# Shares stored beside the token rows and applied at the experts' output; a closing stage with 16 consecutive tokens a partition

**Profile.** How to read it: one execution, slowest core, us unless ns; L and a number is a source line. 1 busy time by engine, 2 the same in 40 slices (tenths; PEclk the granted TensorE clock), 3 DMA queues, 4 the chain that set the end, 5 groups by cost and what they waited for, 6 DMA issues and landing times.

```text
span 325.3 us, 7042 instructions
## 1 busy us (share of the span) xinstructions
PE 245.8 (76%) x2054; PEld 212.5 (65%) x2055; DVE 187.7 (58%) x598; ACT 123.1 (38%) x357; POOL 114.7 (35%) x149
## 2 busy tenths in 40 slices
PE   2869698979889898794543499999999999993000
PEld 1647376757666676573433499999999999992000
DVE  1324455847686676736447766665656666651790
ACT  2134546564665847451200232333333323320152
POOL 8000010202032121304100627777676767652251
PEclk9997957997999989859555599999999999999555
DMA  6650535454554564530050101111111111221821
GB/s 166 173 97 2 102 111 96 128 88 129 113 162 77 180 131 86 131 110 0 16 140 10 37 19 43 48 48 48 47 45 45 48 48 48 43 39 51 234 81 48
DMA packets 46154, 26.60 MB, mean 82 GB/s; under 512 B 20358, under 2 KB 40662, under 8 KB 46134
## 3 DMA queue, kind: packets, MB, share of 16 engines
q1 hardware_dynamic: 43638, 21.25, 26.8%
q0 software_dynamic: 2496, 5.12, 5.8%
HBM read 18.55 MB, written 7.80 MB: 81 GB/s over the span
## 4 chain that ended last, share of the span: by engine, by line
PE 59%; DVE 13%; DMA 11%; issue 8%; ACT 3%; POOL 2%; SPq 1%; ACTq 0%; POOLq 0%; DVEq 0%
PE bank L589 22%; PE bank L598 10%; DMA qk_t<-qk_dram 5%; PE bank L385 4%; PE bank L405 4%; PE bank L386 3%; DMA qk_dram<-qk_sb 3%; DVE x_all L1160 3%; PE bank L416 2%; PE bank L391 1%; PE bank L583 1%; PE bank L365 1%; DMA w_sb<-y_dram 1%; DVE least_score L817 1%; PE bank L471 1%
## 5 line engine op out<-in xcount | busy, mean ns | idle before, releaser
L1257 POOL DMA_INDIRECT y_dram<-y_sb,to_row x39 | 38.4, 986 | 29.6 <-DVE y_sb L1136 29.6
L1252 POOL DMA_INDIRECT xg<-x_dram,from_row x39 | 38.2, 979 | 28.9 <-DVE from_row L1067 17.3
L1130 DVE TENSOR_TENSOR inner<-gated,bank 128x512 f32<-128x512 f32 x39 | 26.8, 687 | 35.6 <-PE bank L589 35.6
L755 ACT ACTIVATE gated<-bank 128x512 f32<-128x512 f32 x39 | 23.3, 597 | 60.1 <-PE bank L589 60.1
L598 PE MATMUL bank<-w_sb,inner 128*128 x312 | 41.3, 275 | 0.6 <-DVE y_sb L1136 0.6
L589 PE MATMUL bank<-xg_t,above 128*128 128x128 f32 x320 | 40.8, 283 | 0.4 <-ACT xg_t L749 0.4
L589 PEld LDWEIGHTS bank<-xg_t,above 128*128 128x128 f32 x320 | 39.0, 199 | 0.7 <-DVE tied L1082 0.7
L659 ACT ACTIVATE e_sb<-bank,least_score 128x128 f32<-128x128 f32 x128 | 36.0, 386 | 7.6 <-DVE least_score L817 7.6
L598 PEld LDWEIGHTS bank<-w_sb,inner 128*128 128x128 f32 x312 | 37.9, 192 | 0.8 <-issue 0.8
L589 PE MATMUL bank<-xg_t,tied 128*128 128x128 f32 x304 | 37.1, 275 | 0.4 <-ACT xg_t L749 0.4
L589 PEld LDWEIGHTS bank<-xg_t,tied 128*128 128x128 f32 x304 | 35.5, 192 | 0.8 <-issue 0.8
(11 more groups left out here) (173 smaller groups left out, 406.2 us busy)
## 6 DMA issues: line engine op xcount, KB each, us to landing
qk_dram<-qk_sb SPq DMA_DIRECT2D x8, 256.0 KB, 2.1
qk_t<-qk_dram SPq DMA_DIRECT2D x16, 128.0 KB, 3.5
w_sb<-in_L_ffn_w1s SPq DMA_DIRECT2D x8, 256.0 KB, 2.8
w_sb<-in_L_ffn_w3s SPq DMA_DIRECT2D x8, 256.0 KB, 3.0
w_sb<-in_L_ffn_w2s SPq DMA_DIRECT2D x8, 256.0 KB, 3.8
w_sb<-y_dram SPq DMA_DIRECT2D x8, 256.0 KB, 4.9
xs<-in_x SPq DMA_DIRECT2D x8, 128.0 KB, 3.5
v_dram<-v_sb SPq DMA_DIRECT2D x8, 128.0 KB, 2.0
```

What stands on the lines that cost most here:

```text
L755: act.activation(gated[slot][:, :], HID1[slot][:, :], ACT.Silu).then_inc(gated_made, 1)
L1130: dve.tensor_tensor(inner[slot][:, :], gated[slot][:, :], HID3[slot][:, :], ALU.mult).then_inc(inner_made, 1)
L1252: pool.indirect_dma_start(out=xg[at][:, :], out_offset=None, in_=x2_dram.rearrange("b t e -> (b t) e"), in_offset=bass.IndirectOffsetOnAxi ...
L1257: pool.indirect_dma_start(out=y_dram, out_offset=bass.IndirectOffsetOnAxis(ap=to_row[:, s:s + 1], axis=0), in_=y_sb[s % 2][:, :], in_offse ...
```

**Old kernel.**

| what | value |
|---|---|
| median of three runs | 325.55 us |
| the profiled execution's own time | 327.11 us |
| its span in the profile | 325.3 us, mean granted TensorE clock 0.861 |
| busy: TensorE matmul / VectorE / ScalarE / GpSimd | 245.8 / 187.7 / 123.1 / 114.7 us |
| last logits copied; first gather issued | 165.43; 179.67 us |
| expert stage: first turn of rows; end of the last scatter | 182.73; 298.73 us |
| one tile: from one turn of rows to the next on TensorE | 2.79 us (287.46 to 290.25) |
| one tile on GpSimd | gather 0.98, scatter 0.99, a pause of 0.30 after each |
| one tile on VectorE | product 0.69, two weight copies 0.76, copy out of PSUM 0.28 us |
| y rows read back | issued from 298.73, first use at 302.72 us |
| closing stage, root and shift of a pair on GpSimd | 0.70 and 0.2 us |
| one pair of the closing stage on VectorE | 1.71 us |
| last VectorE instruction; last ScalarE instruction; end of span | 316.70; 319.68; 325.3 us |

**Reference program.**

```python
x = _layernorm(x + _L0_attn_ref(x, W1, W2, W3, Wo), axis=-1)
x = _layernorm(x + _L0_xattn_ref(ctx_1024, x, Wq), axis=-1)
x = _layernorm(x + _L0_ffn_ref(x, gate_w, w1s, w2s, w3s), axis=-1)

# _L0_ffn_ref: E = 8 experts, I = 512, TOP_K = 2
logits = x @ gate_w
probs = softmax(logits)
rw, sel = top_k(probs, TOP_K)
rw = rw / sum(rw, axis=-1, keepdims=True)
comb = sum(one_hot(sel, E) * rw[..., None], axis=1)
for e in range(E):
    inter = silu(x @ w1s[e]) * (x @ w3s[e])
    out = out + comb[:, e:e + 1] * (inter @ w2s[e])
```

**Change tried.** x2's rows in DRAM become 130 words wide. Behind the 128 features stand the token's two shares. Since the two shares are normalised over the two chosen experts alone, they are 1/(1+e) and e/(1+e), with e the exponential of the second largest logit less the largest. VectorE takes the largest logits of each batch as they come (`keep_top`), the shares are worked out in two parts (14 batches, then two), and stored beside the rows. A gather brings the two shares with the row; two small operations on VectorE pick the one that the slot stands for (`share_of`), and the copy out of PSUM multiplies with it. The share arithmetic of 13 operations that stood at the start of the expert stage is gone. The VectorE loop of the expert stage is unrolled by four tiles instead of two. In the closing stage a partition holds 16 consecutive tokens: reads and stores of a quarter have 2 KB together for each partition, GpSimd adds the first y row for a quarter at once, VectorE the second, and then the statistics, root and shift are made for four columns, and ScalarE's 16 activations and four stores of 256 KB follow. Lines removed are mostly left out below; they stand in the kernel above.

```diff
+XW = E + 2
...
+        x2_dram = nc.dram_tensor("x2_dram", (B, S, XW), F32, kind="Internal").ap()
...
+        xg = ring(sb, "xg", [128, XW])
+        part_share, slot_share = ring(sb, "part_share", [128, 1]), ring(sb, "slot_share", [128, 1])
...
+        sums = x_all
...
-                sp.dma_start(x2_dram[bass.ds(2 * u, 2)].rearrange("b t e -> t b e"), x2[slot][:, :, :]).then_inc(x2_stored[slot], 16)
+                sp.dma_start(x2_dram[bass.ds(2 * u, 2)].rearrange("b t e -> t b e")[:, :, 0:E], x2[slot][:, :, :]).then_inc(x2_stored[slot], 16)
...
             store_x2(6, 0)
+
+            def store_shares(part, step):
+                rows = (slice(0, B - 2), slice(B - 2, B))[part]
+                sp.wait_ge(share_step, step)
+                sp.dma_start(x2_dram[rows].rearrange("b t e -> t b e")[:, :, E:E + 2], shares[:, rows, :]).then_inc(shares_in, 16)
+
+            store_shares(0, 5)
             store_x2(7, 1)
+            store_shares(1, 10)
             sp.wait_ge(y_added, 2 * PAIRS)
+
+            rows_of = "(p i) e -> p i e"
+            for slot in range(2):
+                sp.wait_ge(x2_stored[slot], 16 * PAIRS // 2)
+            sp.dma_start(sums[:, :, :], x2_dram.rearrange("b t e -> (b t) e")[:, 0:E].rearrange(rows_of, i=B)).then_inc(x2_back, 16)
             sp.wait_ge(scattered[0], 16 * ((SLOTS + 1) // 2))
             sp.wait_ge(scattered[1], 16 * (SLOTS // 2))
             for q in range(QUARTERS):
+                cols = slice(q * B // QUARTERS, (q + 1) * B // QUARTERS)
                 for choice in range(2):
+                    sp.dma_start(y_rows[:, choice, cols, :], y_dram[choice * ROWS:(choice + 1) * ROWS, :].rearrange(rows_of, i=B)[:, cols, :]).then_inc(rows_in[2 * q + choice], 16)
+            for q in range(QUARTERS):
+                cols = slice(q * B // QUARTERS, (q + 1) * B // QUARTERS)
+                sp.wait_ge(out_made, (q + 1) * B // QUARTERS)
+                sp.dma_start(out.rearrange("b t e -> (b t) e").rearrange(rows_of, i=B)[:, cols, :], out_rows[:, cols, :]).then_inc(out_stored, 16)
+            sp.wait_ge(out_stored, 16 * QUARTERS)
 
...
                 pe.wait_ge(gathered[ring], 16 * k + 16)
-                pe.transpose(XG_T, xg[ring][:, :], ident).then_inc(xgt_ps, 1)
...
             cross_copy_e(7)
+
+            def share_exps(part, step):
+                rows = (slice(0, B - 2), slice(B - 2, B))[part]
+                act.wait_ge(share_step, step)
+                act.activation(second_exp[:, rows], gap[:, rows], ACT.Exp).then_inc(share_exp, 1)
+
+            share_exps(0, 1)
             copy_x2_t(7, TURN[0][:, 0:256])
+            share_exps(1, 6)
 
             act.wait_ge(total_ps, 1)
...
...
+            for i in range(B):
+                act.wait_ge(shift3_made, i * QUARTERS // B + 1)
+                act.activation(out_rows[:, i, :], sums[:, i, :], ACT.Identity, bias=shift3[:, i:i + 1], scale=rstd3[:, i:i + 1]).then_inc(out_made, 1)
...
 
+            def keep_top(u):
+                dve.wait_ge(logit_sb, u + 1)
+                for b in range(2):
+                    dve.max(top[:, bass.ds(2 * u + b, 1), :].rearrange("t o e -> t (o e)"),
+                            logits[:, bass.ds(2 * u + b, 1), :].rearrange("t o e -> t (o e)")).then_inc(top_made, 1)
+
+            def share_gap(part):
+                rows = (slice(0, B - 2), slice(B - 2, B))[part]
+                dve.wait_ge(top_made, rows.stop)
+                dve.tensor_tensor(gap[:, rows].rearrange("t (b o) -> t b o", o=1), top[:, rows, 1:2], top[:, rows, 0:1], ALU.subtract).then_inc(share_step, 1)
+
+            def share_parts(part):
+                rows, step = (slice(0, B - 2), slice(B - 2, B))[part], 5 * part + 1
+                dve.wait_ge(share_exp, part + 1)
+                dve.tensor_scalar(exp_sum[:, rows], second_exp[:, rows], 1.0, None, ALU.add).then_inc(share_step, 1)
+                dve.wait_ge(share_step, step + 1)
+                dve.reciprocal(gap[:, rows], exp_sum[:, rows]).then_inc(share_step, 1)
+                dve.wait_ge(share_step, step + 2)
+                dve.tensor_copy(shares[:, rows, 0:1], gap[:, rows].rearrange("t (b o) -> t b o", o=1)).then_inc(share_step, 1)
+                dve.tensor_tensor(shares[:, rows, 1:2], gap[:, rows].rearrange("t (b o) -> t b o", o=1),
+                                  second_exp[:, rows].rearrange("t (b o) -> t b o", o=1), ALU.mult).then_inc(share_step, 1)
+
             def compare(u):
...
                 if age >= 2:
                     compare(u - 2)
+                    keep_top(u - 2)
...
             keep_logits(6)
             compare(6)
+            keep_top(6)
             cross_sum(7)
+            share_gap(0)
             norm2(7, 1)
             dve.wait_ge(joined, PAIRS - 1)
             dve.tensor_reduce(rank[:, 0:B - 2, :], above[:, 0:B - 2, :, :], AXIS_X, ALU.add).then_inc(ranks_made, 1)
             apply2(7, 1, 3, False)
+            share_parts(0)
             keep_logits(7)
+            keep_top(7)
+            share_gap(1)
 
 
...
+
+            share_parts(1)
...
+            step(dve.tensor_scalar(is_choice[:, :, :], taken[:, :, :], 0.0, None, ALU.is_gt))
             step(dve.tensor_scalar(is_empty[:, :], number[:, :], 0.0, None, ALU.is_equal))
             dve.wait_ge(route_step, 27)
+            step(dve.scalar_tensor_tensor(out=number[:, :], in0=is_choice[:, 1, :], scalar=float(ROWS), in1=number[:, :], op0=ALU.mult, op1=ALU.add))
             dve.wait_ge(route_step, 28)
             step(dve.tensor_tensor(is_empty[:, :], is_empty[:, :], table["spare"], ALU.mult))
             dve.wait_ge(route_step, 30)
...
-            step(dve.tensor_reduce(l_top[:, :], logits[:, :, :], AXIS_X, ALU.max))
-            dve.wait_ge(route_step, 32)
-            step(dve.tensor_tensor(l_less[:, :, :], logits[:, :, :], spread(l_top[:, :].rearrange("t (b o) -> t b o", o=1), [128, B, NE]), ALU.subtract))
...
-            step(dve.tensor_tensor(share[:, :, :], share[:, :, :], spread(p_sum[:, :].rearrange("t (o b) -> t o b", o=1), [128, 2, B]), ALU.mult))
-
+            dve.scalar_tensor_tensor(out=to_row[:, :], in0=is_empty[:, :], scalar=-1.0, in1=number[:, :], op0=ALU.add, op1=ALU.add).then_inc(lists_made, 1)
+
+            def share_of(s, at, k):
+                dve.wait_ge(gathered[at], 16 * k + 16)
+                dve.tensor_tensor(part_share[at][:, :], xg[at][:, E + 1:E + 2], is_choice[:, 1, bass.ds(s, 1)], ALU.mult).then_inc(part_made, 1)
+                wait_alone(dve, part_made, s + 1)
+                dve.scalar_tensor_tensor(out=slot_share[at][:, :], in0=xg[at][:, E:E + 1], scalar=is_choice[:, 0, bass.ds(s, 1)], in1=part_share[at][:, :],
+                                         op0=ALU.mult, op1=ALU.add).then_inc(slot_share_made, 1)
 
...
+            def keep_y(s, at, age, earlier):
                 dve.wait_ge(yslot_ps, s + 1)
+                dve.wait_ge(slot_share_made, s + 1)
+                if age >= 2:
+                    dve.wait_ge(scattered[at % 2], 16 * earlier)
+                dve.tensor_scalar(y_sb[at % 2][:, :], Y_SLOT, slot_share[at][:, :], None, ALU.mult).then_inc(yslot_sb, 1)
+
+            def tile(s, at, k, age, has_after=True):
+                product_of(s, at % 2)
                 if has_after:
+                    set_weights(s + 2, at % 2)
+                share_of(s, at, k)
+                if age >= 1:
+                    keep_y(s - 1, (at - 1) % RING, age - 1, 2 * k + (at - 1) // 2)
 
             for s in range(RING):
+                tile(s, s, 0, s)
+            with dve.Fori(0, RUNS) as i:
+                for at in range(RING):
+                    tile(RING * i + RING + at, at, i + 1, RING)
             for s in range(LAST_FROM, SLOTS):
...
+                tile(s, s % RING, s // RING, RING, s + 2 < SLOTS)
+            keep_y(SLOTS - 1, (SLOTS - 1) % RING, RING, (SLOTS - 1) // 2)
+
+
+            for q in range(QUARTERS):
+                cols = slice(q * B // QUARTERS, (q + 1) * B // QUARTERS)
+                dve.wait_ge(rows_in[2 * q + 1], 16)
+                dve.wait_ge(first_added, q + 1)
+                dve.tensor_tensor(sums[:, cols, :], sums[:, cols, :], y_rows[:, 1, cols, :], ALU.add).then_inc(both_added, 1)
+                dve.wait_ge(both_added, q + 1)
+                for i in range(cols.start, cols.stop):
+                    dve.bn_stats(stats3[:, i, :], sums[:, i, :]).then_inc(stats3_made, 1)
+                for i in range(cols.start, cols.stop):
+                    dve.wait_ge(stats3_made, i + 1)
+                    dve.bn_aggr(mv3[:, i, :], stats3[:, i, :]).then_inc(mv3_made, 1)
+                dve.wait_ge(mv3_made, cols.stop)
+                dve.tensor_scalar(var3[:, cols].rearrange("p (i o) -> p i o", o=1), mv3[:, cols, 1:2], EPS, None, ALU.add).then_inc(var3_made, 1)
+                dve.tensor_scalar(less3[:, cols].rearrange("p (i o) -> p i o", o=1), mv3[:, cols, 0:1], -1.0, None, ALU.mult).then_inc(var3_made, 1)
 
...
```

(88 more changed lines are left out.)

41 lines of the change are left out of this document (2 added, 39 removed).

**Predicted.** TensorE was taken to pace the expert stage and VectorE to run unbroken in the closing stage. Terms of -2.4 and +1.8 gave -0.6 us, with larger transfers about -1.0: 324.6 us, range 322.0 to 328.5.

**After the run.** The edit cost 0.85% of the run time.

The changed kernel takes 329.04 us (median of 4 runs, 327.52 to 329.47), the kernel before 325.75 us beside it. The ratio is 1.0085, with an interval of 1.0046 to 1.0124: slower by 0.85%. A second measurement of both gave 327.98 against 325.51 us, ratio 1.0070 (1.0030 to 1.0111). The medians are over all executions; the ratios leave out the slow ones, over 1.5% above the fastest of the same kernel.

A forecast was written before the change was run, and what follows sets the result against it.

The forecast's parts named there:

- the first: Expert stage: TensorE sets the pace, so share operations, scaled eviction and two more words per gathered row cost nothing.
- The strongest way to the other side: Expert stage: gathers of 520-byte rows 0.4 us longer make GpSimd the bound, some 35 tiles at 0.2 us, about 331.5 us.
- The closing stage: After the experts: 14.3 us instead of 16.96, 2.7 less; a larger last store gives back 0.3, net -2.4 us.
- VectorE's four quarters: Closing stage: add, statistics, aggregates and small operations, with waits about 2.5 us a quarter, 10 us for four.
- the end behind the last result: End of the closing stage: a last store of twice the size costs 0.3 us more.
- The maxima of the logits: Attention stages: two max operations a pair at 0.17 us each, half on the path over six pairs, about 1 us added.
- The routing: Behind the last logits: two more maxima and the gap add 0.5 us before the comparison.
- The store of the shares: Before the first gather: the store has over ten microseconds and should be hidden.

**Why the prediction was wrong.**

The forecast was 324.6 us, about 1 us faster, with 36% for faster by over 0.5%. The kernel became 0.85% slower, 329.04 against 325.75 us, outside the range of 322.0 to 328.5.

The step that failed is the first: "VectorE has idle time in each tile, so the share operations, the scaled eviction and the two words more in each gathered row should be absorbed". (The eviction is VectorE's copy of w2's product out of PSUM.) VectorE did have idle time, about 1.0 us of a 2.79 us tile (0.69, 0.76 and 0.28 us of work). But it lay behind the eviction, and the share operations were put ahead of it. They and the wait between them take 0.6 us, and the eviction itself grew from 0.28 to 0.35 us. The eviction thus ended 0.10 us before TensorE's turn of the next rows (its transpose) instead of 0.79 us. TensorE loads the weights for its next product with w2 beside that turn, and it has one PSUM region for the product. In the changed kernel this load never started sooner than 0.24 us after the end of the eviction, so in every second tile it came late, and the next turn followed after 2.92 us instead of 2.79. In a second trace three of four tiles took 2.84 to 2.91 us, with the same mean of 2.86 us over ten tiles. That is the main cause of the measured outcome: the expert stage became 2.6 to 3.1 us longer, where zero was forecast.

With the same operations moved behind the eviction the stage took 107.9 us instead of 110.1 to 110.6, and the kernel 326.18 us, level with the old one's 325.51 beside it. With the operations and the multiplying eviction added to the old kernel and nothing else changed, the stage took 2.0 us longer and the kernel 327.78 against 325.77 us. So 2.2 to 2.7 us of the stage's loss came back with the order alone; the cause of the 0.4 us that stay is open. The trace before had shown most of this: 0.79 us of room behind each eviction, less the 0.7 us that was added ahead of its end, leaves 0.1. That 0.24 us are needed could not be read there.

The strongest way to the other side was named as a slower gather on GpSimd. It was not the cause: the gathers went from 0.98 to 1.04 us on the mean, GpSimd stayed inside the tile, and with the gathers as wide and only VectorE's order changed the pace of 2.79 us came back.

The closing stage was forecast at 2.4 us less and gave 1.9 to 2.3 us less, by the time from the last turn of rows to the end, which also holds the late evictions of the last tiles. The number nearly held, but its terms were off both ways, so that is in part luck. From first row to last result the stage took 15.6 us, not 14.3. VectorE's four quarters took 11.2 us where 10 was forecast, because three of the four operations that add epsilon to the variances took 0.70, 1.22 and 1.17 us instead of 0.17; each ended within 0.03 us of the end of a GpSimd add. Those are 2.6 us on VectorE's unbroken run; without them a quarter takes about 2.2 us, under the 2.5 of the forecast. Against that the first rows came 0.6 us sooner after the reads, and the end behind the last result was 0.6 us shorter instead of 0.3 longer.

The maxima of the logits, two for each pair of batches, were forecast at 1 us in the attention stages. Two take 0.24 us, not 0.34. Between two traces with the same granted clock throughout the attention stages, one with the maxima and one without, the last logits differ by 0.3 us (163.47 against 163.18). With twelve maxima moved into idle time the kernel took 327.36 us against 327.98, which is too close to tell 0.3 from 1 us. The routing lost 0.35 us, with 0.5 forecast. The store of the shares was hidden, as forecast: the first gather still followed its list of rows. Another 0.4 us lies between the span and the execution's own time (2.22 to 2.35 us with the change, 1.75 to 1.89 without); no term stood for it, and its cause is open.

In the two traces of the changed kernel the parts behind the last logits and outside the span add up to +1.6 us (3.1 experts, -2.3 closing, 0.4 routing, 0.4 outside the span) and +1.4 us (2.6, -1.9, 0.3, 0.4). With 0.3 us for the maxima that is 1.9 and 1.7 us. The medians differ by 3.3 and 2.5 us; the intervals of the ratios reach down to 1.5 and 1.0 us, so the parts lie inside them, and whether there is more is not settled. One thing that spreads the times is TensorE's granted clock. From 145 to 151 us it stood at the lower of its two levels (0.50) in three of the five traces with the change, and at the upper (1.00, in one trace 0.88) in the other two and in all three of the old arrangement. The logits of the seventh pair then came 11.2 to 11.3 us after those of the sixth instead of 10.1 to 10.2. Whether the change makes this more frequent, eight traces do not show.

**What to carry to other kernels.**

Idle time of an engine absorbs new work only if it lies where the work is put: before adding to an in-order engine, find what each later instruction in the tile releases, and compare its end with the start of what waits for it. Here 0.6 us of work ahead of an eviction made the stage of 39 tiles 2.6 to 3.1 us longer, and the same operations behind it 0.4 us. And a second buffer is not a sure substitute for the right order: with a second PSUM region for w2's product and the order left as it was, the regular wait was gone, but other stalls of up to 1.1 us, their cause open, kept the stage at 110.45 us.

**What the runs showed of the hardware.**

GpSimd and VectorE operations on SBUF seem to have held each other up. In the closing stage of the changed kernel VectorE's `tensor_scalar` on 128x4 took 0.17 us alone, and 1.22 us when it started 0.08 us behind a GpSimd add of 128x512 (310.61 and 310.53 us), to end at 311.83, 0.03 us after the add. The other way round, GpSimd's power on 128x4 took 1.49 to 1.53 us where it started beside VectorE's add of two SBUF tiles, and 1.01 us in the last quarter, which has no such add. The Trainium skill, page "SBUF — State Buffer", section "Who interferes with whom", says that `tensor_scalar` in its two-port form and GpSimd exclude each other for a whole instruction, and that a VectorE instruction with two SBUF inputs contends with GpSimd's reads. The trace agrees with both (1.22 against 0.17 us, 1.50 against 1.01 us), though no run took the overlap away, and none shows which form the `tensor_scalar` had.

The wait between two dependent VectorE operations of 128x1, the two that work out a share, showed as 0.16 to 0.26 us idle, as much as the operations themselves (0.15 and 0.22 us).

A released PSUM region was not used at once. TensorE's weight load for w2's product, which waits for the eviction of the product before, began at the soonest 0.24 us after the eviction's end (257.54 to 257.78 us; 235.61 to 235.85 in the old kernel with the share operations added). With two regions, where it does not wait for that eviction, it began 0.04 us after its end in one tile and 0.06 us before it in another.

A load that missed its place beside the turn of rows cost about 0.13 us whether it was 0.14 or 0.06 us late. In one tile it began at 257.78, 0.14 us behind the turn, the eight matmuls took 1.15 instead of 1.06 us, and the next turn came after 2.92 us. Two tiles earlier it began at 251.97, 0.06 us behind the turn at 251.91, and the next turn came after 2.94 us.
